# A graph network on one core: the counting row of VectorE's comparisons read from PSUM instead of SBUF

**Trace summary.** One profiled execution on the slowest core, in us unless ns is written; L12 is line 12 of the kernel. 1 busy time (PEld: TensorE's weight loads), 2 busy tenths in 40 slices (PEclk: granted clock), 3 DMA queues, 4 the chain that ended last, 5 costly groups with the idle time before them and its releaser, 6 DMA issues. The chain is left out here.

```text
span 19840.9 us, 347099 instructions
## 1 busy us (share of the span) xinstructions
PE 13993.8 (71%) x105836; PEld 10177.6 (51%) x105836; DVE 7772.3 (39%) x15825; ACT 6089.5 (31%) x17350; POOL 14622.2 (74%) x15495
## 2 busy tenths in 40 slices
PE   4666688887888788878888788878888333333333
PEld 4555455555555555555555555555555333333333
DVE  2111255544555455545555455545554211121111
ACT  0111144444444444434444444444444000000000
POOL 5777577776777577767777577767776677767776
PEclk9999988888888888888888888888888555555555
DMA  3333222222222222222222222222222111110001
GB/s 70 75 75 75 64 63 64 64 61 60 64 64 63 57 64 64 63 58 63 64 64 63 57 64 64 63 58 65 63 64 60 28 26 26 26 24 14 14 14 19
DMA packets 1216403, 1077.17 MB, mean 54 GB/s; under 512 B 808924, under 2 KB 1059275, under 8 KB 1214257
## 3 DMA queue, kind: packets, MB, share of 16 engines
q1 hardware_dynamic: 517300, 716.31, 11.7%
q0 software_dynamic: 450144, 231.37, 9.1%
q10 hardware_dynamic: 248688, 126.31, 2.1%
HBM read 927.17 MB, written 145.58 MB: 54 GB/s over the span
## 5 line engine op out<-in xcount | busy, mean ns | idle before, releaser
L915 POOL DMA_INDIRECT xg<-feat,idxb x12504 | 12750.5, 1020 | 3616.5 <-issue 3451.9
L1010 PE MATMUL bank<-xm,ehg 128*128 128x384 f32 x18756 | 7603.3, 567 | 1909.4 <-DVE xm L943 1850.4
L943 DVE SCALAR_TENSOR_TENSOR xm<-iota_w,rk,xg 128x384 f32<-128x384 f32 x9378 | 5480.7, 617 | 5911.9 <-DMA xg<-feat,idxb 4674.5
L1010 PEld LDWEIGHTS bank<-xm,ehg 128*128 128x128 f32 x18756 | 4079.1, 223 | 4939.3 <-issue 3132.1
L1130 ACT ACTIVATE gb<-bank 128x384 f32<-128x384 f32 x9378 | 4478.6, 491 | 4389.9 <-PE bank L1010 4387.8
L1067 PE MATMUL bank<-xg,gb 128*128 128x32 f32 x6252 | 1392.5, 401 | 2858.1 <-DVE xg L976 1435.3
L1067 PEld LDWEIGHTS bank<-xg,gb 128*128 128x128 f32 x6252 | 1357.5, 331 | 2893.2 <-issue 2888.7
L915 POOL DMA_INDIRECT gb<-feat,idxb x1563 | 1610.8, 1031 | 452.1 <-issue 432.7
L1107 ACT ACTIVATE cp<-bank 128x32 f32<-128x32 f32 (+1 forms) x471 | 93.3, 198 | 5431.2 <-PE bank L1074 5429.3
L1027 PE MATMUL bank<-gb,w 128*32 128x120 f32 x60288 | 1740.4, 268 | 4.8 <-ACT ct L1144 4.8
L952 DVE COPY gs<-gsel 128x2 f32 (+1 forms) x1413 | 281.1, 199 | 3529.7 <-PE bank L1074 3469.0
(11 more groups left out here) (152 smaller groups left out, 6368.3 us busy)
## 6 DMA issues: line engine op xcount, KB each, us to landing
ehg<-ehid SPq DMA_DIRECT2D x942, 640.0 KB
xg<-feat,idxb POOLq DMA_INDIRECT x12504
ehid<-ehg ACTq DMA_DIRECT2D x157, 640.0 KB, 3.3
eft<-in_ef_t SPq DMA_DIRECT2D x157, 160.0 KB, 3.3
ehg<-in_ef_e SPq DMA_DIRECT2D x157, 160.0 KB
gb<-feat,idxb POOLq DMA_INDIRECT x1563
idxb<-in_srcg SPq DMA_DIRECT2D x1413, 5.0 KB
nodesum<-cp ACTq DMA_DIRECT2D x1413, 16.0 KB
```

The costliest lines, as they stand in the source:

```text
L915: pool.indirect_dma_start(out=xe[:, r, j, 0:D], out_offset=None, in_=feat[:, :], in_offset=bass.IndirectOffsetOnAxis(ap=idxb[:, r, j:j + 1 ...
L943: dve.scalar_tensor_tensor(xm[:, q, :].rearrange("p (i w) -> p i w", w=W), iota_w[:, None, :].to_broadcast([128, D, W]), rk[:, b, j:j + 1] ...
L1010: pe.matmul(ps[q][:, 0:D * W], lhsT=ehg[:, b, KF * j:KF * j + KF], rhs=xm[:, q, :], start=True, stop=True).then_inc(e_pt, 1)
```

**Timings so far.**

| what | before |
| --- | --- |
| time, median of 3 runs | 19852.58 us (19851.07 to 19872.12) |
| profiled execution, span from first to last instruction | 19840.9 us |
| GpSimd busy | 14622.2 us, 74% |
| TensorE matmul busy | 13993.8 us, 71% |
| VectorE busy | 7772.3 us, 39% |
| ScalarE busy | 6089.5 us, 31% |
| TensorE's mean granted clock | 0.808 of full speed |
| DMA, mean over the span | 54 GB/s |

**Reference program.**

```python
h = relu(layernorm(x)); x = x + relu(concat([h, mean(h[src])]) @ W + b)      # layer 0, kind 0
out = relu(h @ lin0.T + b)                                                    # layer 1, kind 1, six steps
w_e = (relu(e_feat @ en1.T + b) @ en2.T + b2).reshape(-1, 32, 32)
for _ in range(6):
    msg = einsum('ei,eio->eo', out[src], w_e)
    out = h = gru(relu(segment_sum(msg, dst) + conv_bias), h)
x = x + out
x = x + (1 + eps) * h + segment_sum(relu(h[src] + edge_feat), dst)            # layer 2, kind 2
x = x + segment_sum(dis[src] * (src != dst) * dis[dst] * h[src], dst) + ...   # layer 3, kind 3
```

**Patch.** At the start of each dense sweep VectorE copies the counting row (12 wide in kind 1, 128 wide otherwise) into PSUM bank 7 and waits for it. Three VectorE instructions then read the row from there. The chained sums of kind 1, which were in bank 7, move to columns 32 to 63 of bank 6, beside the folded sums, and two waits keep TensorE's writes and ScalarE's reads of that bank apart.

```diff
 @block.vector
+    counts = iota_w if kind == 1 else iota_n
+    dve.tensor_copy(ps[7][:, 0:counts.shape[1]], counts[:, :]).then_inc(e_io, 1)
     ...
+    dve.wait_ge(e_io, 1)
 # spread (kind 1), once for a group: onehot
-                      iota_w[:, None, :].to_broadcast([128, GT, W]), ALU.is_equal)
+                      ps[7][:, None, 0:W].to_broadcast([128, GT, W]), ALU.is_equal)
 # spread (kind 1), ten for a group: xm
-                      iota_w[:, None, :].to_broadcast([128, D, W]), rk[:, b, j:j + 1],
+                      ps[7][:, None, 0:W].to_broadcast([128, D, W]), rk[:, b, j:j + 1],
                       xg[:, r, j, :, None].to_broadcast([128, D, W]),
 # messages (kinds 0, 2, 3), once for a group
-    dve.tensor_tensor(member[:, b, :, :], iota_n[:, None, :].to_broadcast([128, GT, WIN]),
+    dve.tensor_tensor(member[:, b, :, :], ps[7][:, None, 0:WIN].to_broadcast([128, GT, WIN]),
                       dstrel_t[:, bass.ds(g * GT, GT), None].to_broadcast([128, GT, WIN]), ALU.is_equal)
 # TensorE, fold (kind 1)
     wait(pe, e_cs, g)
+    wait(pe, e_cp, g - 1)
 # TensorE, chain (kind 1)
-    pe.matmul(ps[7][:, 0:D], lhsT=same[:, b, :], rhs=cs[:, b, 0:D], start=True, stop=False)
-    pe.matmul(ps[7][:, 0:D], lhsT=gs[:, b, 1:1 + WIN], rhs=cp[:, 1 - b, 0:D], start=False, stop=True
+    pe.matmul(ps[6][:, D:2 * D], lhsT=same[:, b, :], rhs=cs[:, b, 0:D], start=True, stop=False)
+    pe.matmul(ps[6][:, D:2 * D], lhsT=gs[:, b, 1:1 + WIN], rhs=cp[:, 1 - b, 0:D], start=False, stop=True
 # ScalarE, kind 1
-    act.activation(cp[:, b, 0:D], ps[7][:, 0:D], ACT.Copy)
+    act.activation(cp[:, b, 0:D], ps[6][:, D:2 * D], ACT.Copy)
-    wait(act, e_ch, g - 1)
+    wait(act, e_ch, g)
     act.activation(cs[:, b, 0:D], ps[6][0:SL, 0:D], ACT.Copy)
```

More of the change, by code:

```diff
@@ L490, in bass_gnn @@
         e_st = [sem(f"slots_stored{b}") for b in range(2)]
-        (e_rk, e_oh, e_mat, e_pay, e_xm, e_pt, e_s1, e_g, e_sx, e_s2, e_cs, e_ch, e_cp, e_cz, e_tk, e_hp, e_hr, e_w1, e_cq, e_ct, e_gs) = [sem(n) for n in (
+        (e_rk, e_oh, e_mat, e_pay, e_xm, e_pt, e_s1, e_g, e_sx, e_s2, e_cs, e_ch, e_cp, e_cz, e_tk, e_hp, e_hr, e_w1, e_cq, e_ct, e_gs, e_io) = [sem(n) for n in (
             "ranks_copied", "onehot_ready", "slot_matrices_ready", "payload_ready", "spread_ready", "outer_in_psum",
@@ L494, in bass_gnn @@
             "chained_in_psum", "chained_ready", "chain_zeroed", "pool_ticked",
-            "hidden_in_psum", "hidden_ready", "en1_in", "transposed_in_psum", "transposed_evacuated", "group_row_copied")]
+            "hidden_in_psum", "hidden_ready", "en1_in", "transposed_in_psum", "transposed_evacuated", "group_row_copied", "iota_in_psum")]
         edge_sems = (*e_idx, *e_ld, *e_ef, *e_hs, *e_nc, e_hp, e_hr, e_cq, e_ct, e_gs, *e_st, e_rk, e_oh, e_mat, e_pay, e_xm, e_pt, e_s1, e_g, e_sx, e_s2, e_cs,
-                     e_ch, e_cp, e_cz, e_tk)
+                     e_ch, e_cp, e_cz, e_tk, e_io)
         def edge_phase(kind, p):
@@ L937, in spread @@
                                           rk[:, b, :, None].to_broadcast([128, GT, W]),
-                                          iota_w[:, None, :].to_broadcast([128, GT, W]), ALU.is_equal).then_inc(e_oh, 1)
+                                          ps[7][:, None, 0:W].to_broadcast([128, GT, W]), ALU.is_equal).then_inc(e_oh, 1)
                         wait(dve, e_ga[r], m * (16 * GT) + 16 * n_tiles(g))
@@ L1104, in store @@
                         if kind == 1:
-                            act.activation(cp[:, b, 0:D], ps[7][:, 0:D], ACT.Copy).then_inc(e_cp, 1)
+                            act.activation(cp[:, b, 0:D], ps[6][:, D:2 * D], ACT.Copy).then_inc(e_cp, 1)
                         else:
```

**After the run.** The edit saved 5.1% of the run time.

| what | before | after |
| --- | --- | --- |
| time, median of 4 runs each | 19861.54 us (19851.07 to 19872.12) | 18843.28 us (18839.07 to 18857.28) |
| ratio, 95% interval | | 0.9488 (0.9476 to 0.9499) |
| profiled execution: span | 19840.9 us | 18855.4 us (its own time 18857.28 us) |
| GpSimd busy | 14622.2 us | 13627.9 us |
| TensorE's mean granted clock | 0.808 | 0.822 |

The kernel became 5.1% faster: 1018 us by the medians, 985.5 us by the two spans.

What follows compares the result with a forecast made beforehand. GpSimd's issue of gathers was taken to bound every sweep. Of about 1000 to 1140 us of lengthened gathers a fifth would stay and about 800 us go, all from the end: 19050 us, range 18850 to 19600.

Steps and rivals of the forecast that it cites:

- What bounds the kernel: All sweeps: GpSimd's issue of gathers sets the time; in 2000 us, 1427 gathers take 1446.0 us and gaps before them 412.8.
- The cause: Gathers beside VectorE instructions with two SBUF tensors: held back from SBUF, 1.97 us against 0.94 undisturbed; removing one tensor frees them.
- The rival: Gathers beside VectorE: the lengthening comes from VectorE's writes or its other operand and stays, at 19850 us; same time 0.10.
- the stretch: Gathers' time beyond the undisturbed 0.94 us: about 1140 us over all sweeps, or about 1000 with a floor of 0.95.
- Other costs: Row copy for each sweep is nothing; two new waits are on work already done or awaited; PSUM operand hidden by VectorE's waiting.
- The clock: TensorE: if anything its clock gains by fewer pauses; no size given.
- the size of what stays: Gather lengthening left after the change, beside kinds 2 and 3 additions and products, same-node comparison, small copies: put at a fifth.
- the fifth: Share of VectorE's work beside gathers put down to instructions the change leaves alone; about 800 us should go from GpSimd's path.

**Why the prediction was right in its mechanism and too cautious in its size.**

The forecast was 19050 us, in a range of 18850 to 19600; the kernel took 18843.28 us, 7 us under the range. The saving was 1018 us where about 800 had been forecast.

- **What bounds the kernel.** It said that GpSimd's issue of gathers sets every sweep. Right: between the two profiled executions gather time fell by 994.7 us (14361.3 to 13366.6) and the span by 985.5.
- **The cause.** It said that a VectorE instruction with two SBUF tensors holds a gather back, and that taking one tensor out frees it. Right, and this is the main cause of the measured outcome. Before, all 3323 gathers that began well inside a multiplication (128x384) or a window comparison of kinds 0, 2 and 3 (128x1280; 0.10 us or more after its start, 0.15 us or more before its end) took 0.967 us or more; after, none of 3388 such gathers took more than 0.962. With one more 128x1280 comparison for each group, 2100 us of VectorE work, the kernel took 18851.59 us when one tensor lay in PSUM and 19655.35 us when both lay in SBUF. With the counting row of the multiplications back in SBUF and fixed numbers from PSUM in place of the features, the kernel was as fast as with the change, 18852.25 us. The rival, that VectorE's writes or its other operand make the stretch, falls with these: both stayed as they were, and the stretch went. The Trainium skill, SBUF — State Buffer, "SBUF: two separate sides", tells of a port pair shared by VectorE and GpSimd as "an exclusive lock, not a bandwidth split", taken by an instruction with two SBUF inputs against a GpSimd operation that reads SBUF, or by one in a two-port mode. This trace agrees for the first: 1.97 us against 0.94 beside one and the same 1.49 us comparison, before and after.
- **Other costs.** It said that the shared bank, the two new waits and the copy of the row for each sweep are worth nothing, and that a PSUM operand costs VectorE nothing that counts. Right: with the shared bank and its waits alone the ratio was 1.0003 (0.9993 to 1.0012), and the multiplication went from 617 to 614 ns. The copy was not measured by itself.
- **The clock.** It said that TensorE's clock would gain, if anything. The mean granted clock rose from 0.808 to 0.822; the idle time before the large matmuls fell from 1909.4 to 1591.1 us. That is a consequence: the span moved by no more than what GpSimd gave back.
- **The step that failed** is the size of what stays. The forecast took "about 1000" us of stretches, put a fifth of them, 200 us, down to the additions and products of kinds 2 and 3, the same-node comparison and the small copies, and let 800 us go. With a median of 945 ns as the floor, the stretches before were 14361.3 - 14067 x 0.945 = 1068 us, and those after 13366.6 - 13293.3 = 73 us: 7%, not 20%. Of the 195 us that were missing from the forecast in gather time (994.7 against 800), some 140 come from the fifth and some 54 from a total put too low. The medians lie 23 us further apart than this gather time and the spans 9 us less; that is the spread between executions.
- **Why the fifth was too much.** As a share of VectorE's time it was about right: 1320 of 7772 us were other instructions than the three that changed, 17%. But most of those hold nothing back. Giving each long gather before to the instruction that it ended behind, the 9378 multiplications held back 602 us, the 471 window comparisons 391, the additions and the products of kinds 2 and 3 together 57, the 942 one-hots 4, and the same-node comparison and the small copies under 1. (The 14 us that remain are single gathers that fit nothing and differences of up to 0.02 us from the floor.) After the change the additions and products still hold back 57 us, with two tensors in SBUF, and are most of the 73. So what stays has to be counted by instructions with two SBUF tensors beside gathers, not by VectorE's time.
- **What one instruction costs.** All 3323 gathers that began well inside a multiplication or a window comparison ended 0.81 to 0.84 us after it, where an undisturbed gather takes 0.94. So a gather is held only if the instruction runs on for some 0.13 us after the gather's start (0.94 - 0.81), and then for what is left of it: of 183 gathers with less than 0.125 us left, none took more than 0.955 us. A gather that began before the instruction passes: of 1907 such gathers 2 took more than 0.965 us. A short instruction is therefore hit more rarely and has less left: 0.06 us for each at 617 ns (602 us for 9378) and 0.57 at 1486 ns (the added comparison, 804 us for 1413). An estimate from these edges comes near: of an instruction of L us, the first 0.10 and the last 0.13 us hold nothing, and if a gather begins every 1.25 us at any moment, the mean cost is (L - 0.23)^2 / 2.5, which is 0.06 and 0.63 us. In the sweeps of kinds 0, 2 and 3 the prices were others for the same length or nearly: 0.83 us for a window comparison of 1492 ns, and 0.17 and 0.19 us for an addition and a product of 0.50 us. That the place against the gathers is more fixed there is a likely reason, not a tested one. No run varied the length of one instruction alone.

**What to carry to other kernels.**

Where GpSimd's gathers set the time, read the longest gather beside the median and look at what VectorE runs beside the long ones. Then take one operand of the long VectorE instructions out of SBUF, even a constant row: here the instruction kept its length and the kernel gained 5.1% with an engine that was not the bottleneck doing the same work. Go by the instructions with two tensors in SBUF that run beside gathers: many of 0.6 us cost more in all (602 us) than few of 1.5 us (391 us), and instructions with one tensor and scalars, as the same-node comparison, cost under 1 us. A large plain copy from SBUF to SBUF beside gathers is to be counted as well.

**What the runs showed of the hardware that was not expected.**

- A plain fp32 copy from SBUF to SBUF, with one tensor read, holds gathers back too: 370 to 448 us for 1413 copies. The Trainium skill, SBUF — State Buffer, "SBUF: two separate sides", names such a copy as a two-port instruction that locks GpSimd out of writing descriptors. The runs here agree that it holds gathers, with 1.15 us against 0.94 for a gather that began inside it, and 1.23 us for one that began 0.29 us before it.
- A held gather does not start anew: it ended 0.81 to 0.84 us after an instruction with two SBUF tensors (3323 gathers before the change), where an undisturbed one takes 0.94. So it is held some 0.13 us after its own start.
- The copy holds gathers at a second, late place as well: 656 gathers that had begun up to 0.68 us before a copy took up to 1.61 us and ended 0.12 us after it (1413 copies of 128x1280, added to the changed kernel).
- The hold also goes the other way. Copies took 811 ns at the least, and those that began 0.55 to 0.65 us after a gather took about 1.0 us. The same-node comparison of the recurrent sweeps, unchanged, had a mean of 347 ns (longest 351) before and 372 ns (longest 584) after; the long ones began mostly 0.4 to 0.65 us after a gather's start and ended 0.99 us after it. Before the change 144 began in that stretch and none was longer; why it waits only after the change is open.
- VectorE took 1486 ns for 128x1280 whether the repeated row came from SBUF or PSUM.
